# Mamba's first stages by halves, with x_proj and dt_proj as one matrix

### Which function is being tuned?

```python
def mamba_block(x, in_w, cw, cb, xp_w, dtp_w, dtp_b, a_log, dp, out_w, d_state, dt_rank):
    di = a_log.shape[0]
    xz = jnp.einsum('bld,ed->ble', x, in_w)
    x_in, z = (xz[..., :di], xz[..., di:])
    xc = jax.nn.silu(causal_conv1d(x_in, cw, cb))
    x_dbl = jnp.einsum('bld,ed->ble', xc, xp_w)
    dt = x_dbl[..., :dt_rank]
    Bm = x_dbl[..., dt_rank:dt_rank + d_state]
    Cm = x_dbl[..., dt_rank + d_state:]
    dt = jax.nn.softplus(jnp.einsum('blr,dr->bld', dt, dtp_w) + dtp_b)
    A = -jnp.exp(a_log)
    y = selective_scan(xc, dt, Bm, Cm, A, dp)   # h = exp(dt*A)*h + dt*B*u ; y = sum over states of h*C
    y = y * jax.nn.silu(z)
    return jnp.einsum('bld,ed->ble', y, out_w)
```

### What does the change do?

The matrix of dt_proj times that of x_proj's dt rows is computed once, ahead of the first chunk, into `dt_w` (a product of 256 by 256 for each layer), and dt then comes from `xc` in one product over 256 channels; `dtr` is gone. The copy of x from PSUM, the taps, silu of x, the dt products, softplus's end, `du` and the first `dBu` go by halves, each with its own count. Silu of z is issued in `m_xz`, ahead of silu of x. Softplus computes max(v, 0) plus the correction in `m_exp`, and the masked log is added in `m_soft`. The B rows are copied and stored after Exp (`m_b`), and the split into bf16 parts (`m_c`) is issued behind `m_soft`. The diff, cut to its core:

```diff
         rms = "rms_sum rms_squares rms_std rms_out"
-        start_m = "m_in m_xz m_conv m_silu m_xp m_bc m_dt m_exp m_soft"
+        start_m = "m_in m_xz m_conv m_silu m_dt m_exp m_b m_soft m_c"
         end_m = "y_end y_copy y_turn y_gate m_out m_outT m_w1 m_gelu1 m_w2 m_gelu2 v_turn " + rms
...
@@ -444,17 +445,17 @@
                 if c + 1 < CHUNKS:
                     first_experts(c + 1)
 
-            def m_bc(c, l):
+            def m_b(c, l):
                 sp.wait_ge(b_src_ok.sem, b_src_ok.at(c, l + 1))
                 sp.dma_start(t["b_rows"][c * LAYERS + l, :, 0:N(c)], b_src[:, 0:N(c)]).then_inc(b_stored.sem, 16)
 
             def b_load(c, i):
-                sp.wait_ge(dbu_ok.sem, dbu_ok.at(c, max(i - B_RING + 1, 0)))
+                sp.wait_ge(dbu_ok.sem, dbu_ok.at(c, 2 * max(i - B_RING + 1, 0)))
                 l, s = divmod(i, DS)
                 sp.dma_start(b_row[:, i % B_RING, 0:N(c)], t["b_rows"][c * LAYERS + l, s, 0:N(c)].partition_broadcast(P))\
                     .then_inc(b_in[i % B_RING].sem, 16)
 
-            def m_exp(c, l):
+            def m_soft(c, l):
                 sp.wait_ge(b_stored.sem, b_stored.at(c, 16 * (l + 1)))
                 for s in range(B_RING):
...
@@ -706,25 +707,31 @@
                     pe.wait_ge(fin_v.sem, fin_v.at(c, 0))
                 for j in range(2 * HALVES):
                     last = pe.matmul(pm[:, j, 0:N(c)], in_w[:, l, j * P:(j + 1) * P], src[:, 0:N(c)], start=True, stop=True)
-                    if j % 2:
+                    if j != HALVES:
                         last.then_inc(in_ps.sem, 1)
 
-            def m_xp(c, l):
-                pe.wait_ge(cv_ok.sem, cv_ok.at(c, l + 1))
-                for j in range(HALVES):
-                    last = pe.matmul(pm[0:DTR, 0, 0:N(c)], xp_dt[:, l, j, :], xc[:, j, 0:N(c)], start=(j == 0), stop=(j == 1))
-                last.then_inc(xp_ps.sem, 1)
-                for j in range(HALVES):
-                    last = pe.matmul(pm[0:PARTS * 2 * DS, 1, 0:N(c)], xp_bc[:, l, j, :], xc[:, j, 0:N(c)],
-                                     start=(j == 0), stop=(j == 1))
-                last.then_inc(xp_ps.sem, 1)
+            def decay(c, _):
+                pe.wait_ge(pro_v.sem, 8)
+                for l in range(LAYERS):
+                    for j in range(HALVES):
+                        last = pe.matmul(pm[:, l, j * DI:(j + 1) * DI], xp_dt[:, l, j * P:(j + 1) * P], dtp_w[:, l, :],
+                                         start=True, stop=True)
+                    last.then_inc(pro_p.sem, 1)
 
             def m_dt(c, l):
-                pe.wait_ge(xp_dt_ok.sem, xp_dt_ok.at(c, l + 1))
+                pe.wait_ge(pro_a.sem, 5 + HPG)
+                pe.wait_ge(in_x.sem, in_x.at(c, 3 * (l + 1)))
                 pe.wait_ge(in_z.sem, in_z.at(c, l + 1))
                 for j in range(HALVES):
-                    last = pe.matmul(pm[:, 2 + j, 0:N(c)], dtp_w[:, l, j * P:(j + 1) * P], dtr[:, 0:N(c)], start=True, stop=True)
-                last.then_inc(dt_ps.sem, 1)
+                    pe.wait_ge(cv_ok.sem, cv_ok.at(c, 2 * l + j + 1))
+                    for m in range(HALVES):
+                        last = pe.matmul(pm[:, m, 0:N(c)], dt_w[:, l, j, m * P:(m + 1) * P], xc[:, j, 0:N(c)],
+                                         start=(j == 0), stop=(j == 1))
+                        if j:
+                            last.then_inc(dt_ps.sem, 1)
+                    last = pe.matmul(pm[0:PARTS * 2 * DS, 2, 0:N(c)], xp_bc[:, l, j, :], xc[:, j, 0:N(c)],
+                                     start=(j == 0), stop=(j == 1))
+                last.then_inc(bc_ps.sem, 1)
 
             def y_sum(c, i):
...
@@ -829,6 +836,9 @@
             def decay(c, _):
                 act.wait_ge(late.sem, 16 * n_late)
                 act.activation(A_neg[:, :, :, :], A_neg[:, :, :, :], ACT.Exp).then_inc(pro_a.sem, 1)
+                for l in range(LAYERS):
+                    act.wait_ge(pro_p.sem, 3 + l)
+                    copy(dt_w[:, l, :, :], pm[:, l, :].rearrange("p (j n) -> p j n", j=HALVES)).then_inc(pro_a.sem, 1)
 
             def ln_T(c, k):
...
@@ -920,33 +930,34 @@
                 act.wait_ge(cv_v.sem, cv_v.at(c, 8 * l))
                 act.wait_ge(init.sem, INIT)
                 copy(xi[:, l, :, 0:TAPS - 1], xi[:, l, :, before(c):before(c) + TAPS - 1]).then_inc(in_x.sem, 1)
-                act.wait_ge(in_x.sem, in_x.at(c, 2 * l + 1))
-                act.wait_ge(in_ps.sem, in_ps.at(c, 2 * l + 1))
-                copy(xi[:, l, :, TAPS - 1:TAPS - 1 + N(c)], pm[:, 0:2, 0:N(c)]).then_inc(in_x.sem, 1)
+                act.wait_ge(in_x.sem, in_x.at(c, 3 * l + 1))
+                for j in range(HALVES):
+                    act.wait_ge(in_ps.sem, in_ps.at(c, 3 * l + 1 + j))
+                    copy(xi[:, l, j, TAPS - 1:TAPS - 1 + N(c)], pm[:, j, 0:N(c)]).then_inc(in_x.sem, 1)
+                act.wait_ge(in_ps.sem, in_ps.at(c, 3 * l + 3))
+                act.wait_ge(y_v.sem, y_v.at(c, Y_GATE * l))
+                act.activation(sz[:, :, 0:N(c)], pm[:, 2:4, 0:N(c)], ACT.Silu).then_inc(in_z.sem, 1)
 
             def m_silu(c, l):
-                act.wait_ge(cv_v.sem, cv_v.at(c, 8 * (l + 1)))
-                act.activation(xc[:, :, 0:N(c)], cv[:, :, 0:N(c)], ACT.Silu).then_inc(cv_ok.sem, 1)
-                act.wait_ge(in_ps.sem, in_ps.at(c, 2 * l + 2))
-                act.wait_ge(y_v.sem, y_v.at(c, 3 * l))
-                act.activation(sz[:, :, 0:N(c)], pm[:, 2:4, 0:N(c)], ACT.Silu).then_inc(in_z.sem, 1)
-
-            def m_bc(c, l):
-                act.wait_ge(xp_ps.sem, xp_ps.at(c, 2 * l + 1))
-                copy(dtr[:, 0:N(c)], pm[0:DTR, 0, 0:N(c)]).then_inc(xp_dt_ok.sem, 1)
-                act.wait_ge(xp_ps.sem, xp_ps.at(c, 2 * l + 2))
-                act.wait_ge(m1_ps.sem, m1_ps.at(c, l))
-                copy(b_src[:, 0:N(c)], pm[0:DS, 1, 0:N(c)]).then_inc(b_src_ok.sem, 1)
+                for j in range(HALVES):
+                    act.wait_ge(cv_v.sem, cv_v.at(c, 8 * l + (6, 8)[j]))
+                    act.activation(xc[:, j, 0:N(c)], cv[:, j, 0:N(c)], ACT.Silu).then_inc(cv_ok.sem, 1)
 
             def m_exp(c, l):
 
-                act.wait_ge(dt_ps.sem, dt_ps.at(c, l + 1))
                 act.wait_ge(sp_v.sem, sp_v.at(c, 5 * l))
                 for j in range(HALVES):
-                    last = act.activation(sp_d[:, j, 0:N(c)], pm[:, 2 + j, 0:N(c)], ACT.Abs, bias=dtp_b[:, l, j:j + 1])
-                last.then_inc(sp_abs.sem, 1)
-                act.wait_ge(sp_abs.sem, sp_abs.at(c, l + 1))
+                    act.wait_ge(dt_ps.sem, dt_ps.at(c, 2 * l + j + 1))
+                    act.activation(sp_d[:, j, 0:N(c)], pm[:, j, 0:N(c)], ACT.Abs, bias=dtp_b[:, l, j:j + 1]).then_inc(sp_abs.sem, 1)
+                act.wait_ge(sp_abs.sem, sp_abs.at(c, 2 * (l + 1)))
                 act.activation(sp_e[:, :, 0:N(c)], sp_d[:, :, 0:N(c)], ACT.Exp, scale=-1.0).then_inc(sp_a.sem, 1)
+
+            def m_b(c, l):
+                act.wait_ge(bc_ps.sem, bc_ps.at(c, l + 1))
+                act.wait_ge(m1_ps.sem, m1_ps.at(c, l))
+                copy(b_src[:, 0:N(c)], pm[0:DS, 2, 0:N(c)]).then_inc(b_src_ok.sem, 1)
+
+            def m_soft(c, l):
                 act.wait_ge(sp_a.sem, sp_a.at(c, 2 * l + 1))
                 act.activation(sp_l[:, :, 0:N(c)], sp_e[:, :, 0:N(c)], ACT.Ln, bias=1.0).then_inc(sp_a.sem, 1)
 
@@ -954,21 +965,28 @@
                 l, s = divmod(n, DS + 1)
                 i = l * DS + s
                 if s == 0:
-                    act.wait_ge(sp_v.sem, sp_v.at(c, 5 * (l + 1)))
                     act.wait_ge(pro_v.sem, 9)
-                    factors(c, i)
+                    decay0(c, i)
+                    decay1(c, i)
                 if s + 1 < DS:
-                    factors(c, i + 1)
-
-            def factors(c, i):
-
+                    decay1(c, i + 1)
+                    decay0(c, i + 1)
+
+            def decay0(c, i):
                 l, s = divmod(i, DS)
+                if s == 0:
+                    act.wait_ge(dt_ok.sem, dt_ok.at(c, 2 * l + 1))
+                act.wait_ge(scan0_ok.sem, scan0_ok.at(c, i))
+                act.activation(pm[:, 0, 0:N(c)], dt[:, 0, 0:N(c)], ACT.Exp, scale=A_neg[:, l, 0, s:s + 1])\
+                    .then_inc(dA0_ok.sem, 1)
+
+            def decay1(c, i):
+                l, s = divmod(i, DS)
+                if s == 0:
+                    act.wait_ge(dt_ok.sem, dt_ok.at(c, 2 * l + 2))
                 act.wait_ge(scan_ok.sem, scan_ok.at(c, max(i - 1, 0)))
                 act.activation(dA[:, i % 2, 1, 0:N(c)], dt[:, 1, 0:N(c)], ACT.Exp, scale=A_neg[:, l, 1, s:s + 1])\
                     .then_inc(dA1_ok.sem, 1)
-                act.wait_ge(scan0_ok.sem, scan0_ok.at(c, i))
-                act.activation(pm[:, 0, 0:N(c)], dt[:, 0, 0:N(c)], ACT.Exp, scale=A_neg[:, l, 0, s:s + 1])\
-                    .then_inc(dA0_ok.sem, 1)
 
             def y_copy(c, l):
...
@@ -1339,26 +1357,29 @@
 
```

(126 more changed lines are left out.)

### Where does the old version spend its time?

How to read it: one execution, slowest core, us unless ns; L and a number is a source line. 1 busy time by engine, 2 the same in 40 slices (tenths; PEclk the granted TensorE clock), 3 DMA queues, 4 the chain that set the end, 5 groups by cost and what they waited for, 6 DMA issues and landing times.

```text
span 1695.1 us, 17217 instructions
## 1 busy us (share of the span) xinstructions
PE 1256.8 (74%) x5737; PEld 695.5 (41%) x5737; DVE 1233.1 (73%) x2016; ACT 570.3 (34%) x1253; POOL 406.4 (24%) x208
## 2 busy tenths in 40 slices
PE   5999964889677973689867895479967796766264
PEld 2774422457433431346633442245643343233142
DVE  4547759955699668985589876995659966793693
ACT  1432232244433223325343233224343232332331
POOL 3000006600053012820043100750014200360360
PEclk9759976786689986897769997789659997675655
DMA  6002211100012121200012111110012120110110
GB/s 193 2 1 66 66 50 38 63 1 1 26 62 64 51 59 38 81 7 1 16 39 78 49 52 57 44 32 1 1 37 62 58 58 23 57 44 0 50 50 7
DMA packets 49273, 71.43 MB, mean 42 GB/s; under 512 B 7745, under 2 KB 29793, under 8 KB 49057
## 3 DMA queue, kind: packets, MB, share of 16 engines
q1 hardware_dynamic: 47072, 69.28, 13.4%
q10 hardware_dynamic: 2112, 1.05, 0.2%
HBM read 69.00 MB, written 1.31 MB: 41 GB/s over the span
## 4 chain that ended last, share of the span: by engine, by line
PE 45%; DVE 30%; issue 13%; ACT 5%; POOL 3%; DVEq 0%; POOLq 0%; ACTq 0%
DVE hs L1412 7%; DVE hs L1409 5%; PE pa L645 4%; PE pa L630 4%; PE pa L647 4%; PE pa L476 4%; PE pa L546 4%; PE pa L680 3%; PE pm L735 2%; PE pa L574 2%; DVE rot L1243 2%; POOL dBu L1560 2%; DVE yT L1351 2%; DVE rot L1252 2%; PE pm L708 2%
## 5 line engine op out<-in xcount | busy, mean ns | idle before, releaser
L1560 POOL TENSOR_TENSOR dBu<-du,b_row 128x1024 f32<-128x1024 f32 x128 | 318.4, 2487 | 196.2 <-DVE hs L1412 192.4
L970 ACT ACTIVATE pm<-dt,w_a_neg 128x512 f32<-128x512 f32 x128 | 88.4, 690 | 351.7 <-DVE hs L1409 351.4
L760 PE MATMUL pm<-bc_p,w_sel_bc 96*128 96x512 bf16 x128 | 59.4, 464 | 179.8 <-DVE hs L1421 176.0
L1412 DVE TENSOR_TENSOR_SCAN hs<-dA,state,dBu 128x512 f32<-128x512 f32 x128 | 179.3, 1401 | 0.0
L1409 DVE TENSOR_TENSOR_SCAN hs<-pm,state,dBu 128x512 f32<-128x512 f32 x128 | 163.3, 1276 | 21.8 <-POOL dBu L1560 21.8
L735 PE MATMUL pm<-w_ident,hs 128*128 128x128 f32 x1024 | 164.0, 314 | 0.0
L1421 DVE TENSOR_TENSOR hs<-hs,pm 128x1024 f32<-128x1024 f32 x128 | 156.3, 1221 | 5.8 <-PE pm L760 1.4
L735 PEld LDWEIGHTS pm<-w_ident,hs 128*128 128x128 f32 x1024 | 148.2, 165 | 25.9 <-issue 18.3
L894 ACT ACTIVATE rot<-pa 128x512 f32<-128x512 f32 x132 | 78.1, 592 | 218.5 <-PE pa L645 211.2
L1243 DVE SCALAR_TENSOR_TENSOR rot<-rot,pa 128x512 f32<-128x512 f32 x132 | 90.2, 683 | 69.5 <-ACT rot L894 69.3
L630 PE MATMUL pa<-prob,ring 128*128 128x512 f32 x256 | 131.1, 594 | 4.6 <-DVE prob L1254 4.6
(11 more groups left out here) (253 smaller groups left out, 2031.0 us busy)
## 6 DMA issues: line engine op xcount, KB each, us to landing
b_row<-b_rows SPq DMA_DIRECT2D x128, 256.0 KB, 3.2
ring<-in_experts SPq DMA_DIRECT2D x128, 192.0 KB, 2.3
tab<-in_tab SPq DMA_DIRECT2D x4, 1024.0 KB, 5.7
xin<-in_x SPq DMA_DIRECT2D x4, 256.0 KB, 2.9
w_expert_w<-in_expert_w SPq DMA_DIRECT2D x1, 1024.0 KB, 6.4
out_y<-fin ACTq DMA_DIRECT2D x4, 256.0 KB, 2.2
w_wq<-in_wq SPq DMA_DIRECT2D x1, 512.0 KB, 4.1
w_wk<-in_wk SPq DMA_DIRECT2D x1, 512.0 KB, 4.6
```

Source lines behind the costliest of these rows:

```text
L1412: dve.tensor_tensor_scan(hs[:, i % 3, 1, 0:N(c)], dA[:, i % 2, 1, 0:N(c)], dBu[:, i % 2, 1, 0:N(c)], state[:, l, 1, s:s + 1], ALU.mult, AL ...
L1560: alone(dbu_ok, c, i + 1, pool.tensor_tensor(dBu[:, i % 2, :, 0:N(c)], du[:, :, 0:N(c)], b_row[:, i % B_RING, 0:N(c)].unsqueeze(1).to_broa ...
```

### How fast was the old version?

| | before |
|---|---|
| time, median of 3 runs (lowest to highest) | 1703.91 us (1699.72 to 1712.42) |
| the profiled execution: time, span | 1696.91 us, 1695.1 us |
| its mean granted TensorE clock, share of full speed | 0.799 |
| busy: PE, DVE, ACT, POOL | 1256.8, 1233.1, 570.3, 406.4 us |
| chain that ended last: PE, DVE, issue, ACT, POOL | 45%, 30%, 13%, 5%, 3% |

### What happened to the run time?

Change in run time: -1.7%.

| | before | after |
|---|---|---|
| time, median (lowest to highest) | 1706.45 us (1699.72 to 1712.42, 4 runs) | 1676.46 us (1674.48 to 1679.03, 4 runs) |
| ratio | | 0.9828, 95% interval 0.9801 to 0.9856 |
| the profiled execution: time, span | 1696.91, 1695.1 us | 1679.03, 1677.2 us |
| its mean granted TensorE clock | 0.799 | 0.814 |
| busy: PE, DVE, ACT, POOL | 1256.8, 1233.1, 570.3, 406.4 us | 1250.9, 1243.1, 577.6, 414.6 us |

The account below looks back on a forecast made before the run. The prediction took the two Mamba layers' chain of dependent operations, not throughput, as the bound. Gains of 13, 12 and 9 us, less 5, made 29 us, from 1704 to 1675 us; range 1654 to 1702.

Parts of the forecast that it names:

- The chain of the Mamba stages bounds the kernel there: Two Mamba layers: one chain of dependent operations, nothing short of throughput; in the last chunk it sets the end.
- Up to Exp, 3 us less: From in_proj to Exp: 3 us less through overlap of copy, taps and silu by halves and no dtr trip.
- From Exp to the second scan, 14.1 us to 10.5: Softplus operations beside Ln and GpSimd's earlier start shrink 14.1 us to about 10.5; the C split ahead limits it.
- 6.5 us for the start of each of the last chunk's two layers, 13 in all: Undisturbed starts, two in the last chunk: each gains about 6.5 us, together 13.
- 4 us for each first layer beside the router, 12 in all: Three first layers beside the router, with gate work on VectorE in the same gap: 4 us each, 12.
- 3 us for each second layer beside attention, 9 in all: Three second layers beside attention, which shares every queue with them: 3 us gained each, 9.
- 5 us off for table loads and the weight product: Deduction of 5 us for table loads falling between attention's Exps and the weight product at the start.
- The way to a slower kernel: Six mixed starts each lose about 4 us as queues wait, giving 1715 us; slower by over 1% had chance 0.07.

Follow-up runs that it names:

- the second profile of the changed kernel: The changed kernel run again unaltered, on another chip than its first profile; 1676.89 us, ratio to before 0.9864 (0.9789 to 0.9938).

### Why the forecast of 1675 us came out, and which of its steps did not

The main cause of the 30 us is that the stages from in_proj to silu of x, and the dt products behind them, now work by halves, so that TensorE comes to the dt products sooner and, in the last chunk, with its clock up. With the halves alone undone (copy, taps and silu of x whole again, silu of z behind it) the kernel took 1698.6 us beside 1676.9: 22 of the 30 us are gone by the medians, and 16.5 by the two profiles from the first in_proj product to the end.

Two things make it up in the last chunk's second layer, where Exp ends 16.1 us behind the first in_proj product, and 21.0 with whole operations. The first half of silu of x is done at 8.3 us and the second at 9.1, instead of both at 11.1, so that the dt products start 2.8 us sooner. And the first four of their instructions take 1.95 us instead of 3.75; together this is 4.6 of the 4.9 us. TensorE has no work for 1.7 us ahead of them instead of 4.9, and the granted clock, which rises to 1.00 (2.4 GHz) within in_proj's products in both, is still there; in the longer idle time it falls back to 0.50 (1.2 GHz). The Trainium skill, "TensorE: Matmul & The Clock Gate", part 1, says that the throttled clock is the default state and that activity releases it; these rows agree.

The last chunk's two layers show the same in all eight profiles: behind 1.7 to 2.3 us without work the clock was 1.00 (five profiles with halves), behind 4.4 to 7.1 us it was 0.50 (three without). No run changed the idle time alone, so the clock's share, 1.8 us in such a start, is read from the rows. Beside the router the first products behind silu of x ran at 0.50 before and at 0.61 to 1.00 after; beside attention at 0.50 before and after, so the clock gave nothing there.

Point by point:

- **The chain of the Mamba stages bounds the kernel there.** Right. Busy times hardly moved (TensorE 1256.8 to 1250.9 us, VectorE 1233.1 to 1243.1), and 30 us went.
- **Up to Exp, 3 us less.** Too small by half: 22.7 us became 16.1 in the last chunk's second layer, 6.6 less (7.0 in the second profile of the changed kernel). The forecast had the overlap by halves and the missing trip through dtr, but not the clock: before, x_proj stood behind 4.8 us without TensorE work and took 3.67 us for four instructions. The trip through dtr was worth little here: with x_proj and dt_proj as two products again, and the second B/C product kept behind dt, Exp came at 16.2 us.
- **From Exp to the second scan, 14.1 us to 10.5.** This step failed: it became 15.0. What the forecast built on did come: three of softplus's operations run beside Ln, and GpSimd's first product begins 4.7 us after Exp instead of 8.1. The term that was mis-sized is the split of C. The forecast priced its five operations at up to 0.69 us each, as they ran before, 2.9 us in all; put behind softplus they stand beside GpSimd's products and take 7.0. Softplus's last addition stands there too and took 1.64 us instead of 0.69. An estimate from these rows: with 2.9 us for the split the second scan would have started 10.9 us after Exp, close to the forecast. With the split put ahead of softplus's last operations, where GpSimd is idle, it took 3.0 us again, but GpSimd's first product then began 7.8 us after Exp, the first two scans waited for its products, 11.1 and 13.7 us after Exp, and the time stayed at 1678.4. The Trainium skill, "SBUF — State Buffer", section "Who interferes with whom", says that VectorE and GpSimd share a pair of ports, taken as a whole for one instruction, which a copy or cast in a two-port mode needs, as does a VectorE operation with both inputs in SBUF while GpSimd reads SBUF. The trace agrees: the casts from SBUF went from 0.42 to 1.4 us and the subtraction of two SBUF tensors from 0.68 to 2.7, while the cast and the subtraction that read PSUM stayed at 0.68 and 0.69.
- **6.5 us for the start of each of the last chunk's two layers, 13 in all.** Right in size by luck, from the two errors above: the second scan came 5.9 and 5.8 us sooner, by 6.6 less up to Exp and 0.9 more behind it in the second layer, where the forecast had 3 and 3.6 less. The two layers reach their last scan 7.7 and 6.8 us sooner. The last chunk gained 19.6 us in one profile of the changed kernel and 16.1 in the other; the difference lies in what follows the scans and varies from run to run.
- **4 us for each first layer beside the router, 12 in all.** Too high: 7.3 us in one profile, 10.9 in the other, for the three. Exp came 4 to 6 us sooner there, but the second scan only 2.4 to 4.3, with the split of C and the gates held up beside GpSimd.
- **3 us for each second layer beside attention, 9 in all.** Too high: about 1.0 each. In the first chunk Exp came at 28.2 us instead of 37.6, and the second scan at 50.1 instead of 51.8: 14.2 us behind Exp became 21.9. ScalarE's queue has attention's softmax ahead of Ln there; ScalarE stood 5.3 us waiting for VectorE's part of it, and Ln began 7.7 us after Exp instead of 1.3. With the split of C ahead of softplus's last operations these layers gained another 3.4 us each.
- **5 us off for table loads and the weight product.** The weight product cost 2.4 us. ScalarE made six more table loads, of 1.28 us each, in the whole kernel; what of them was waited for was not measured by itself.
- **The way to a slower kernel** (six starts beside router or attention losing 4 us each) did not come: five of the six layers were shorter in both profiles, and one first layer was 1.0 us longer. The mechanism it named, queues that wait for one another, is at work in the second layers beside attention, as the 5.3 us above show.

That the sum came within 2 us is luck as well: the last chunk's gain was too small in the forecast, the gains beside other work too high (measured 16 to 20, 7 to 11 and 3 us against 13, 12 and 9).

The rest of the change carries less. With everything behind Exp as before (softplus and the first products whole, the split of C ahead of softplus) the kernel took 1683.5 us, 7 above the changed kernel and not clear of the noise; with x_proj and dt_proj as two products 1686.1, 10 above. By the medians the shares (22, 7 and 10) sum to more than 30; by the profiles, from the first in_proj product to the end, they are 16.5, 3.4 and 11.5. How they combine, and what the fold does beside other work, stays open.

### What carries over to other kernels?

Split a dependent chain by halves where the engines alternate: here it paid twice, as the matmul engine's idle gap shrank from 4.9 to 1.7 us and its clock was still up behind it. Before moving small operations to another place, see whether GpSimd works there: look at which of VectorE's operations read their inputs from SBUF, and price them by a row taken beside GpSimd (7.0 us here), not by their row alone (2.9). Price what they hold up in the other place too: here it was GpSimd's start, by 3 us. Where a forecast's sum comes out, read its terms in the trace all the same: here one was half of what was measured and one had the wrong sign, and the sum still came out.
